# Mask rows of a deformable convolution: three DMAs of spaced rows become nine of adjacent rows

## The chip, the cores and the metric

One core of one Trainium2 chip runs the kernel. The metric is the device time of one execution in microseconds; lower is better. Three executions of the kernel before took 478.97, 479.03 and 476.39 us, a median of 478.97 us.

## The reference, cut to what matters

The input is x, 8 images of 16 x 16 pixels with 64 channels. A group norm and a deformable convolution are added to x; then tokens pass an attention and a mixture of 16 experts, which the change does not touch. Of the convolution this matters:

```python
om = (xdw @ om_w + om_b).reshape(n, h, w, G, KK * 3)      # G = 8 groups, KK = 9 taps
offset = om[..., :2 * KK].reshape(n, h, w, G, KK, 2)
mask = om[..., 2 * KK:]
...
sampled = ((1 - ty) * (1 - tx))[..., None] * v00 + ...     # bilinear, from value at y0, x0
out = jnp.einsum('nhwgkc,nhwgk->nhwgc', sampled, mask).reshape(n, h, w, c)
return out @ op_w
```

So each image needs, for each of 8 groups and 9 taps, two offsets and one mask value for each of 256 pixels.

## The kernel before, in words

The program has two stages, one after the other: `conv_stage` (line 92) and `token_stage`. The first ends with all engines meeting before the second begins. In `conv_stage` the engines each run their own program, and semaphores order them.

*Offsets and masks.* For one image, TensorE multiplies the depthwise convolution's result by `om_w` (line 283) in two halves: half 0 makes the blocks q = 0 and 1 of 120 rows x 256 pixels, half 1 the block q = 2. ScalarE copies them with their bias into `om_f` (`copy_offsets`, line 488, the copy in line 498) and counts `om_copied` once for each half. Each row of `om_f` is one group of one tap and kind: y offset, x offset or mask. Which row holds what is set on the host by `places` (line 1558), and `laid_out`, `om_w`, `om_b`, `kernel_at` and `sel` follow it. `MASK_ROWS` (line 48) puts the masks of the taps 3j, 3j + 1 and 3j + 2 into the same 8 rows of the three blocks, for j = 0 the rows 0, 8, ..., 56, for j = 1 the rows 1, 9, ..., 57, for j = 2 the rows 64, 71, ..., 113. `PLACE_ROWS` lists the rows left for the offsets.

*Tables.* The bilinear weights are made as products of a y part `a` and an x part `b`, each of 128 rows (16 y or x places of 8 groups) x 9 taps x 256 pixels. TensorE spreads the offsets over the 128 rows with `sel` (line 314), ScalarE takes the absolute value and the hat function (lines 520 and 532) in five pairs of taps: 0 and 1, 2 and 3, 4 and 5, 6 and 7, and 8 alone.

*Masks into `a`.* SyncE copies the mask rows of `om_f` into `mask`, 128 rows, each source row 16 times (`masks`, line 233, the DMA in line 238): three DMAs an image, one for each j, each of 8 source rows x 3 KB and 384 KB written. GpSimd multiplies `a` by `mask` pair by pair (`masked`, line 762, the product in line 768), after waiting for the DMAs that hold the pair's taps.

*Fill.* SyncE then copies `a` into `a_rep` (`fill`, line 241, the DMA in line 250): for each pair, as soon as GpSimd has counted it in `a_done`, four DMAs of 32 adjacent source rows, each row 4 times. That is 16 DMAs of 256 KB (runs of 2 KB) and 4 of 128 KB (runs of 1 KB) an image. `a_rep` has two buffers, one for each parity of the image.

*Sampling.* TensorE multiplies `b` with the values (line 373), VectorE multiplies the product by `a_rep` (lines 674 and 678, 18 products an image, the first of which waits for the first pair's fill), TensorE sums (line 393).

*Order.* SyncE's program is one queue in order: `masks(0)`, `fill(0)`, `masks(1)`, `fill(1)` and so on. `masks(n)` waits for both halves of `om_copied` of image n. ScalarE's `copy_offsets` for the next image overwrites `om_f`, so for half 0 it waits for all mask DMAs of the image before and for all five of GpSimd's products.

Of the kernel before, what the change touches and what calls it, by code (L numbers as in the profile page):

```python
# [31 lines left out]
P = 128  # L32
IMAGES, H, W, C = 8, 16, 16, 64
PIX = H * W
TT = IMAGES * PIX // P
TPI = PIX // P
GROUPS = 8
GC = C // GROUPS
TAPS = 9
# [4 lines left out]
QUADS = 3  # L44
SLABS = IMAGES // 2
SELS = 6
ROWS = 120
MASK_ROWS = [slice(0, 64, 8), slice(1, 64, 8), slice(64, 114, 7)]
PLACE_ROWS = {0: [r for r in range(64) if r % 8 > 1], 64: [r for r in range(64, 120) if r % 7 != 1 or r > 113]}
BANK = 512  # L50
PAIRS = (TAPS + 1) // 2
BATCHES = TAPS
# [7 lines left out]
def positive(value):  # L60

    return not isinstance(value, int) or value > 0


def count(eng, value):

    return value if isinstance(value, int) else eng.snap(value)
# [24 lines left out]
def conv_stage(nc, d, t_tok, pack, pack_in):  # L92


    with ExitStack() as ctx:
# [3 lines left out]
        def sem(name):  # L99
            return ctx.enter_context(nc.semaphore(name))  # L100

        keep = sb("keep", [P, KEEP_COLS])
        at = dict(zip(KEEP, columns(KEEP)))
# [8 lines left out]
        om_b = keep[:, at["om_b"]]  # L112
        kernel_at = keep[:, at["kernel_at"]]
        start = sb("start", [P, START_COLS])
        ahead = dict(zip(START, columns(START)))
        om_w = start[:, ahead["om_w"]].rearrange("p (q c) -> p q c", q=QUADS)
        sel_f = start[:, ahead["sel"]]
        grid_f = start[:, ahead["grid"]]
        sel = sb("sel", [P, SELS, P], F32R)
# [16 lines left out]
        om_f = sb("om_f", [P, QUADS, PIX])  # L136
# [30 lines left out]
        om_copied = sem("om_copied")  # L167
# [9 lines left out]
        a_hat = sem("a_hat")  # L177
        a_done = sem("a_done")
        b_done = sem("b_done")
        mask_in = [sem(f"mask_in{j}") for j in range(QUADS)]  # L180
        a_filled = [[sem(f"a_filled{k}_{h}") for h in range(2)] for k in range(PAIRS)]
        sampled = sem("sampled")
        weighted = sem("weighted")
# [27 lines left out]
        def outs(n, r):  # L211

            return len(REPS) * n + r - len(BY_DVE)

        def pair_taps(k):

            return slice(2 * k, min(2 * k + 2, TAPS))
# [7 lines left out]
        @block.sync  # L225
        def _(sp):
            sp.dma_start(x_turned[:, :, :, :].rearrange("p s y x -> p (s y x)"), d["x_turned"]).then_inc(x_in, 16)
            sp.dma_start(keep[:, :], d["keep"]).then_inc(keep_in, 16)
            sp.dma_start(start[:, :], d["start"]).then_inc(start_in, 16)
            sp.dma_start(t_tok[:, :, :], xview).then_inc(tokens_in, 16)  # L230
            sp.dma_start(pack[:, :], d["attention"]).then_inc(pack_in, 16)

            def masks(n):

                sp.wait_ge(om_copied, 2 * n + 2)
                for j in range(QUADS):
                    src = om_f[MASK_ROWS[j], :, :].rearrange("g q x -> g (q x)")
                    sp.dma_start(mask[:, QUADS * j:QUADS * (j + 1), :].rearrange("p q x -> p (q x)"),
                                 src.unsqueeze(1).broadcast_to([GROUPS, P // GROUPS, QUADS * PIX])).then_inc(mask_in[j], 16)

            def fill(n, par):

                used = count(sp, WPI * (n - 1))
                if positive(used):
                    sp.wait_ge(weighted, used)
                for k in range(PAIRS):
                    sp.wait_ge(a_done, PAIRS * n + k + 1)
                    for m in range(DUOS):
                        src = a[32 * m:32 * m + 32, pair_taps(k), :]
                        sp.dma_start(a_rep[par][:, m, pair_taps(k), :],  # L250
                                     src.unsqueeze(1).broadcast_to([32, 4, src.shape[1], PIX]))\
                          .then_inc(a_filled[k][m // 2], 16)

            masks(0)
            fill(0, 0)
            masks(1)
            fill(1, 1)
            with sp.Fori(1, IMAGES // 2) as it:
                for par in range(2):
                    masks(2 * it + par)  # L260
                    fill(2 * it + par, par)
# [209 lines left out]
        def _(act):  # L471
# [16 lines left out]
            def copy_offsets(half, n):  # L488
                act.wait_ge(om_ps, 2 * n + half + 1)
                if positive(2 * n + half - 1):  # L490
                    act.wait_ge(om_low, 2 * n + half - 1)
                if positive(n) and half == 0:
                    for j in range(QUADS):
                        act.wait_ge(mask_in[j], 16 * n)
                    act.wait_ge(a_done, PAIRS * n)
                bank = ps_m[:, :] if positive(n) else ps_t[0][:, half, :]
                for q in range(2 - half):
                    op = act.activation(om_f[0:ROWS, 2 * half + q, :], bank[0:ROWS, q * PIX:(q + 1) * PIX],  # L498
                                        ACT.Identity, bias=om_bias[0:ROWS, 2 * half + q:2 * half + q + 1])
                op.then_inc(om_copied, 1)  # L500
# [231 lines left out]
        @block.gpsimd  # L732
        def _(pool):
            pool.memset(minus_half[:, :], -0.5).then_inc(zeroed, 1)
            pool.memset(xpad[:, :, :, :], 0.0).then_inc(zeroed, 1)
            pool.wait_ge(zeroed, 2)
            pool.wait_ge(gn_steps, 5)
            pool.tensor_tensor(grstd[:, :], gvar_eps[:, :], minus_half[:, :], ALU.pow).then_inc(gn_pow, 1)

            def low_offsets(half, n):  # L740

                if half == 0 and positive(n):
                    pool.wait_ge(a_done, PAIRS * n)
                pool.wait_ge(om_high, 2 * n + half + 1)
                q = slice(2 * half, 2 + half)
                pool.tensor_tensor(om_r[64:ROWS, q, :], om_f[64:ROWS, q, :], om_r[64:ROWS, q, :].bitcast(F32),
                                   ALU.subtract).then_inc(om_low, 1)

            def tables(n, par, slab):

                pool.wait_ge(keep_in, 16)
                pool.wait_ge(om_low, 2 * n + 2)
                pool.wait_ge(v_done, slab + 1)
                if positive(WPI * (n - 1)):
                    pool.wait_ge(sampled, WPI * (n - 1))
                for j in range(DUO):
                    op = pool.tensor_tensor(vt[par][:, :, j, :, :].rearrange("p h y c -> p y h c"),
                                            v_sb[:, :, par, j, :].rearrange("p y (h c) -> p y h c", h=2),
                                            spread(spread(spread(rows[:, j], 1, H), 2, 2), 3, 4), ALU.mult)
                op.then_inc(vt_ready, 1)  # L760

            def masked(k, n, par):

                pool.wait_ge(a_hat, PAIRS * n + k + 1)
                for j in range(2 * k // QUADS, min(2 * k + 1, TAPS - 1) // QUADS + 1):
                    pool.wait_ge(mask_in[j], 16 * (n + 1))
                v = a[:, pair_taps(k), :]
                pool.tensor_tensor(v, v, mask[:, pair_taps(k), :], ALU.mult).then_inc(a_done, 1)  # L768

            def image(n, par, slab):  # L770
                low_offsets(0, n)
                low_offsets(1, n)
                tables(n, par, slab)
                for k in range(PAIRS):
                    masked(k, n, par)

            image(0, 0, 0)
            image(1, 1, 0)
            image(2, 0, 1)
            with pool.Fori(1, IMAGES // 2 - 1) as it:  # L780
                image(2 * it + 1, 1, it)
                image(2 * it + 2, 0, it + 1)
            image(IMAGES - 1, 1, SLABS - 1)
# [736 lines left out]
def shape_arrays(np):  # L1520
# [10 lines left out]
    at = np.arange(P)  # L1531
    for which in range(SELS):
        for part in (0, 64):
            sel[np.array(PLACE_ROWS[part])[8 * which + at // 16], which, at] = 1.0
        if which < 3:
            sel[ROWS, which], sel[ROWS + 1, which] = -(at % 16), 1.0
        else:
            sel[ROWS, which], sel[ROWS + 2, which] = -(at % 16), 1.0
# [3 lines left out]
    grid[ROWS + 2] = np.arange(W)[None, :]  # L1542
    kernel_at = np.zeros((P, QUADS), np.float32)
    for q in range(QUADS):
        for spots, tap, kind in places(q):
            kernel_at[spots, q] = (tap % 3 - 1, tap // 3 - 1, 0)[kind]

    select = np.zeros((P, EXPERTS // 2, 2, C), np.float32)
    for e in range(EXPERTS):
# [8 lines left out]
def places(q):  # L1558

    y, x, m = 1, 0, 2  # L1560
    spots = [(PLACE_ROWS[part][8 * (3 * at + r):8 * (3 * at + r + 1)], 3 * q + r, kind) for part in (0, 64)
             for at, kind in enumerate((y, x)) for r in range(3)]
    return spots + [(MASK_ROWS[j], 3 * j + q, m) for j in range(QUADS)]


def laid_out(inputs, np):
# [6 lines left out]
    om_w = np.zeros((C, QUADS, P), om.dtype)  # L1573
    om_b = np.zeros((P, QUADS), bias.dtype)
    for q in range(QUADS):
        for spots, tap, kind in places(q):
            j = 2 * TAPS + tap if kind == 2 else 2 * tap + kind
            om_w[:, q, spots] = om[:, :, j]
            om_b[spots, q] = bias[:, j]
    op = f["L0_conv_op_w"].reshape(DUOS, DUO, 2, 4, C).transpose(0, 2, 1, 3, 4)  # L1580
    op_w = np.zeros((DUOS, 32, C), op.dtype)
    op_w[:, 0:16] = op.reshape(DUOS, 16, C)
# [50 lines left out]
```

## Time and profile before

| | us |
|---|---|
| median of three executions | 478.97 |
| the profiled execution's own time | 478.97 |
| its span in the trace | 477.1 |
| TensorE busy in the span (modelled) | 406.5 |
| VectorE busy | 331.4 |
| ScalarE busy | 237.9 |
| GpSimd busy | 136.3 |

Busy times are sums of instructions' durations. A matmul's end is modelled, so a busy TensorE is not TensorE at its peak. The DMA share is the mean busy share of 16 DMA engines. A wait is idle time of an engine, named by what ended it. SPq is SyncE's queue of DMA issues: a piece there lasts from the first issue of a run of equal ones to the end of the last, not to the landing of the data.

### The profile page before, as it was taken

Reading aid. Unit: us, or ns where it says so; the run is one execution under the profiler, and the core shown is the slowest. Engines: PE = TensorE matmul, PEld = TensorE weight load, DVE = VectorE, ACT = ScalarE, POOL = GpSimd, SP = SyncE. Lnnn points to the kernel's source line nnn. Section 1 sums busy time; section 2 is a strip of 40 time slices with the busy share of each in tenths; the row PEclk is TensorE's granted clock in tenths of the full one; section 3 lists DMA queues with packets and bytes.
Section 4 is the critical chain, followed back from the end, with each engine's and each line's share of the span. In section 5 each row is a group of like instructions: output and inputs, shape, how many; then the busy total and the mean of one; then the engine's idle time right before and its main releaser. Section 6 shows DMA issues by size and latency. Waiting matters only on the chain. (4 is left out here: it accounts for less than half of the span.)

```text
span 477.1 us, 9502 instructions
## 1 busy us (share of the span) xinstructions
PE 406.5 (85%) x3188; PEld 222.6 (47%) x3188; DVE 331.4 (69%) x725; ACT 237.9 (50%) x528; POOL 136.3 (29%) x172
## 2 busy tenths in 40 slices
PE   0739989799999899998969745899999999999995
PEld 0612343332433324332323234776676767777673
DVE  3417978569886498876957845668696967768653
ACT  3543544335544256353530034567767676776752
POOL 2242160421503315133040044223332323223322
PEclk9967999979999599998987955589999999999998
DMA  7178687796976968869789060000000000000000
GB/s 215 31 181 222 154 217 209 159 247 143 231 210 154 237 155 218 217 140 229 170 201 239 14 264 1 0 3 0 2 3 11 2 0 3 12 0 3 12 0 13
DMA packets 31672, 53.94 MB, mean 113 GB/s; under 512 B 7056, under 2 KB 11280, under 8 KB 31376
## 3 DMA queue, kind: packets, MB, share of 16 engines
q1 hardware_dynamic: 31632, 53.43, 43.7%
q8 instruction: 22, 0.36, 0.3%
q14 instruction: 18, 0.15, 0.1%
HBM read 5.71 MB, written 0.52 MB: 13 GB/s over the span
## 5 line engine op out<-in xcount | busy, mean ns | idle before, releaser
L674 DVE TENSOR_TENSOR prod<-ps_t,a_rep 128x1024 f32<-128x1024 f32 x128 | 152.6, 1219 | 56.3 <-DMA a_rep<-a 31.4
L768 POOL TENSOR_TENSOR a<-a,mask 128x512 f32<-128x512 f32 (+1 forms) x40 | 46.5, 1179 | 140.2 <-DMA mask<-om_f 125.6
L373 PE MATMUL ps_t<-b,vt 32*128 32x512 f32 x512 | 80.4, 700 | 6.3 <-DVE prod L674 6.2
L393 PE MATMUL ps_d<-prod,keep 128*32 128x512 f32 x512 | 73.1, 645 | 1.2 <-DVE prod L674 0.9
L1222 POOL TENSOR_TENSOR total<-total,share 128x256 f32<-128x256 f32 x56 | 40.9, 730 | 87.6 <-DVE share L1116 87.3
L1100 DVE TENSOR_TENSOR hidden<-ps_h,gated 128x256 f32<-128x256 f32 x128 | 51.4, 415 | 4.0 <-ACT gated L1315 2.4
L1315 ACT ACTIVATE gated<-ps_h 128x256 f32<-128x256 f32 x128 | 47.8, 387 | 8.2 <-PE ps_h L1435 1.9
L520 ACT ACTIVATE a<-ps_m 128x512 f32<-128x512 f32 x28 | 16.7, 598 | 58.8 <-PE ps_m L314 58.8
L1435 PE MATMUL ps_h<-xf,w_h 128*128 128x256 f32 x128 | 44.1, 344 | 2.0 <-ACT gated L1315 2.0
L1116 DVE TENSOR_TENSOR share<-ps_yf,factor 128x256 f32<-128x256 f32 x56 | 23.7, 423 | 30.9 <-issue 12.8
L1309 ACT ACTIVATE factor<-ps_yf 128x256 f32<-128x256 f32 x64 | 24.6, 385 | 37.9 <-PE ps_yf L1470 37.9
L1470 PE MATMUL ps_yf<-hidden,w 128*64 128x256 f32 x256 | 42.2, 409 | 0.0
L314 PEld LDWEIGHTS ps_m<-om_r,sel 128*128 128x128 f32 x128 | 19.5, 192 | 48.3 <-issue 32.1
L373 PEld LDWEIGHTS ps_t<-b,vt 32*128 32x128 f32 x512 | 21.7, 197 | 34.2 <-DVE prod L674 20.1
L1435 PEld LDWEIGHTS ps_h<-xf,w_h 128*128 128x128 f32 x128 | 25.0, 195 | 27.0 <-issue 21.5
L1435 PE MATMUL ps_h<-xf,w_l 128*128 128x256 f32 x128 | 37.0, 289 | 0.0
L1444 PE MATMUL ps_h<-xf,w_h 128*128 128x256 f32 x128 | 36.6, 287 | 0.0
L1444 PE MATMUL ps_h<-xf,w_l 128*128 128x256 f32 x128 | 36.6, 286 | 0.0
L314 PE MATMUL ps_m<-om_r,sel 128*128 128x256 f32 x128 | 32.6, 337 | 0.0
L283 PE MATMUL ps_m<-conv,start 64*128 64x256 f32 x42 | 14.7, 461 | 19.3 <-ACT om_f L498 16.7
L520 ACT ACTIVATE b<-ps_m 128x512 f32<-128x512 f32 x28 | 16.7, 597 | 28.7 <-PE ps_m L314 28.7
L1466 PE MATMUL ps_yf<-dispatch,select 128*128 128x256 f32 x64 | 23.8, 372 | 5.8 <-DVE t_tok L1122 3.3
(149 smaller groups left out, 641.9 us busy)
## 6 DMA issues: line engine op xcount, KB each, us to landing
a_rep<-a SPq DMA_DIRECT2D x128, 256.0 KB, 4.9
mask<-om_f SPq DMA_DIRECT2D x24, 384.0 KB
a_rep<-a SPq DMA_DIRECT2D x32, 128.0 KB, 3.2
w_f<-in_w SPq DMA_DIRECT2D x2, 1024.0 KB, 5.8
start<-in_start SPq DMA_DIRECT2D x1, 960.0 KB, 7.5
x_turned<-in_x_turned SPq DMA_DIRECT2D x1, 512.0 KB, 3.5
t_tok<-in_x SPq DMA_DIRECT2D x1, 512.0 KB, 8.7
w<-in_w SPq DMA_DIRECT2D x1, 512.0 KB, 7.6
```

What stands on the lines that cost most here:

```text
L314: mm = pe.matmul(bank[:, s * PIX:(s + 1) * PIX], sel[:, tap % 3 + 3 * axis, :], om_r[:, tap // 3, :], start=True, stop=True)
L373: mm = pe.matmul(out, vt[par][r, v % 2, :, :, :].rearrange("p j y c -> p (j y c)"), b[par][r, pair_taps(v // 2), :].rearrange("p t x -> p ...
L393: mm = pe.matmul(ps_d[r, :], fold[:, v % 2, :], p, start=v == 0, stop=False, skip_group_check=True)
L520: act.activation(dst[:, pair_taps(k), :].rearrange("p t x -> p (t x)"), ps_m[:, :], ACT.Abs)\
L674: dve.tensor_tensor(p[:, :, :], t[:, :, :], a_rep[par][:, ms, pair_taps(v // 2), :].rearrange("p m t x -> p m (t x)"), ALU.mult).then_inc( ...
L768: pool.tensor_tensor(v, v, mask[:, pair_taps(k), :], ALU.mult).then_inc(a_done, 1)
L1100: dve.tensor_tensor(hidden[u % 4][:, :], ps_h2[u % 2][:, 0:PIX], gated[u % 4][:, :], ALU.mult)\
L1222: pool.tensor_tensor(sums[:, :], sums[:, :], share[p % 2][:, :], ALU.add).then_inc(added, 1)
L1315: act.activation(gated[u % 4][:, :], ps_h1[u % 2][:, 0:PIX], ACT.Silu).then_inc(silu_done, 1)
L1435: mm = pe.matmul(ps_h1[u % 2][:, 0:PIX], w[:, e, :], tokens, start=first, stop=not first)
L1444: mm = pe.matmul(ps_h2[u % 2][:, 0:PIX], w[:, e, :], tokens, start=first, stop=not first)
L1470: mm = pe.matmul(ps_y[64 * k:64 * k + 64, :], w3[:, u % EXPERTS, :], hidden[u % 4][:, :], start=True, stop=True)
```

## The change

Taps get their own mask rows: the tap t lies in block t // 3, in 8 adjacent rows that begin at 48, 56 or 112 for t % 3 = 0, 1 or 2. The offsets take the rows 0 to 47 and 64 to 111. SyncE issues one DMA for each tap (8 source rows x 1 KB, each 16 times, 128 KB written), nine an image. The semaphores `mask_in` count by pairs of taps instead of by j; SyncE waits for half 0 before the taps 0 to 5 and for half 1 before the taps 6 to 8; GpSimd's product for a pair waits for that pair's DMAs alone; ScalarE's copy of half 0 waits for the pairs 0 to 2 of the image before, that of half 1 for the pairs 3 and 4.

```diff
-MASK_ROWS = [slice(0, 64, 8), slice(1, 64, 8), slice(64, 114, 7)]
-PLACE_ROWS = {0: [r for r in range(64) if r % 8 > 1], 64: [r for r in range(64, 120) if r % 7 != 1 or r > 113]}
...
-        mask_in = [sem(f"mask_in{j}") for j in range(QUADS)]
+        mask_in = [sem(f"mask_in{k}") for k in range(PAIRS)]
...
+        def mask_rows(k):
+
+            return [(tap, tap // 3, (48, 56, 112)[tap % 3]) for tap in range(2 * k, min(2 * k + 2, TAPS))]
+
+        def masks_in(k, images):
+
+            return 16 * len(mask_rows(k)) * images
...
             def masks(n):
 
-                sp.wait_ge(om_copied, 2 * n + 2)
-                for j in range(QUADS):
-                    src = om_f[MASK_ROWS[j], :, :].rearrange("g q x -> g (q x)")
-                    sp.dma_start(mask[:, QUADS * j:QUADS * (j + 1), :].rearrange("p q x -> p (q x)"),
-                                 src.unsqueeze(1).broadcast_to([GROUPS, P // GROUPS, QUADS * PIX])).then_inc(mask_in[j], 16)
+                halves = [count(sp, 2 * n + half + 1) for half in range(2)]
+                for k in range(PAIRS):
+                    if k in (0, 3):
+                        sp.wait_ge(om_copied, halves[k // 3])
+                    for tap, q, row in mask_rows(k):
+                        src = om_f[row:row + GROUPS, q, :]
+                        sp.dma_start(mask[:, tap, :], src.unsqueeze(1).broadcast_to([GROUPS, P // GROUPS, PIX]))\
+                          .then_inc(mask_in[k], 16)
...
-                if positive(n) and half == 0:
-                    for j in range(QUADS):
-                        act.wait_ge(mask_in[j], 16 * n)
-                    act.wait_ge(a_done, PAIRS * n)
+                if positive(n):
+                    for k in (range(3) if half == 0 else range(3, PAIRS)):
+                        act.wait_ge(mask_in[k], masks_in(k, n))
+                    if half == 0:
+                        act.wait_ge(a_done, PAIRS * n)
...
                 pool.wait_ge(a_hat, PAIRS * n + k + 1)
-                for j in range(2 * k // QUADS, min(2 * k + 1, TAPS - 1) // QUADS + 1):
-                    pool.wait_ge(mask_in[j], 16 * (n + 1))
+                pool.wait_ge(mask_in[k], masks_in(k, n + 1))
...
-            sel[np.array(PLACE_ROWS[part])[8 * which + at // 16], which, at] = 1.0
+            sel[part + 8 * which + at // 16, which, at] = 1.0
...
-    spots = [(PLACE_ROWS[part][8 * (3 * at + r):8 * (3 * at + r + 1)], 3 * q + r, kind) for part in (0, 64)
-             for at, kind in enumerate((y, x)) for r in range(3)]
-    return spots + [(MASK_ROWS[j], 3 * j + q, m) for j in range(QUADS)]
+    spots = [(part + 8 * (3 * at + r), 3 * q + r, kind) for part in (0, 64) for at, kind in enumerate((y, x))
+             for r in range(3)]
+    return spots + [(row, 3 * q + r, m) for r, row in enumerate((48, 56, 112))]
```

The other lines of the diff fit `kernel_at`, `om_w` and `om_b` to these rows.

## Rows read from the trace of the kernel before

**Rows 1.** The page's 40 slices of 11.9 us, DMA alone.
```profile
DMA  7178687796976968869789060000000000000000
GB/s 215 31 181 222 154 217 209 159 247 143 231 210 154 237 155 218 217 140 229 170 201 239 14 264 1 0 3 0 2 3 11 2 0 3 12 0 3 12 0 13
```

**Rows 2.** Timeline at the stage boundary: start us, duration us, engine, line, operation.
```profile
275.98 0.29 DVE L687 TENSOR_TENSOR t_tok<-ps_m,t_tok 128x128 f32<-128x128 f32 x1 [3.04 <-PE ps_m L305]
276.56 0.82 SPq L967 DMA_DIRECT2D w_f<-in_w  x2
```

**Rows 3.** Timeline of SyncE's queue: images 0, 1, 2 and 7.
```profile
19.16 4.08 SPq L238 DMA_DIRECT2D mask<-om_f  x3
26.38 23.00 SPq L250 DMA_DIRECT2D a_rep<-a  x20
49.43 3.92 SPq L238 DMA_DIRECT2D mask<-om_f  x3
56.71 23.40 SPq L250 DMA_DIRECT2D a_rep<-a  x20
80.37 4.01 SPq L238 DMA_DIRECT2D mask<-om_f  x3
...
232.21 3.98 SPq L238 DMA_DIRECT2D mask<-om_f  x3
```

**Rows 4.** Mask DMAs: issue time ns min/median/max (line 238), and sizes of issues.
```profile
L238 SPq DMA_DIRECT2D mask<-om_f x24: 609/642/2676, 19.2 to 233.6; - x24
...
mask<-om_f SPq DMA_DIRECT2D x24, 384.0 KB
```

**Rows 5.** Windows: stretch, us, busy of each engine, granted clock, DMA share, GB/s.
```profile
3.00:4.00 1.00, 0.00 (x0) 0.00 (x0) 0.00 (x0) 0.00 (x0) 0.00 (x0) 1.00 0.97 343
22.00:26.00 4.00, 2.34 (x12) 2.14 (x11) 2.23 (x5) 3.90 (x8) 0.92 (x1) 1.00 0.48 101
55.30:58.00 2.70, 2.29 (x18) 0.46 (x10) 2.70 (x3) 1.42 (x5) 1.28 (x1) 1.00 0.49 99
62.00:80.40 18.40, 16.68 (x246) 7.19 (x246) 13.24 (x14) 7.89 (x16) 4.99 (x7) 1.00 0.87 222
84.00:88.00 4.00, 4.00 (x37) 1.78 (x37) 3.65 (x5) 1.98 (x5) 1.28 (x1) 1.00 0.48 101
110.04:140.65 30.61, 29.51 (x339) 11.83 (x338) 26.74 (x29) 15.04 (x30) 8.53 (x9) 1.00 0.79 197
```

**Rows 6.** Waits from 40 to 262 us: us in total, times, longest.
```profile
POOL a L768 <- DMA mask<-om_f: 118.1, 20, 17.0
DVE prod L674 <- PE ps_t L373: 21.9, 34, 2.3
DVE prod L674 <- DMA a_rep<-a: 21.4, 11, 4.6
...
SPq L250 <- POOL a L768: 22.1, 9, 3.3
```

**Rows 7.** Timeline of GpSimd, image 1: its mask products.
```profile
55.40 1.28 POOL L768 TENSOR_TENSOR a<-a,mask 128x512 f32<-128x512 f32 x1 [15.68 <-DMA mask<-om_f]
59.58 2.71 POOL L768 TENSOR_TENSOR a<-a,mask 128x512 f32<-128x512 f32 x2 [2.90 <-DMA mask<-om_f]
63.16 1.97 POOL L768 TENSOR_TENSOR a<-a,mask 128x512 f32<-128x512 f32 x2 [0.87 <-DMA mask<-om_f]
```

**Rows 8.** Timeline of ScalarE: the offsets' copies, images 0 and 2.
```profile
17.27 0.84 ACT L498 ACTIVATE om_f<-ps_t,om_bias 120x256 f32<-120x256 f32 x2 [3.33 <-PE ps_t L283]
18.67 0.46 ACT L498 ACTIVATE om_f<-ps_t,om_bias 120x256 f32<-120x256 f32 x1
...
67.12 0.47 ACT L498 ACTIVATE om_f<-ps_m,om_bias 120x256 f32<-120x256 f32 x1
```

**Rows 9.** Timeline of TensorE: eight sampling matmuls in two images; granted clock by windows.
```profile
37.01 2.09 PE L373 MATMUL ps_t<-b,vt 32*128 32x512 f32 x8
261.88 1.14 PE L373 MATMUL ps_t<-b,vt 32*128 32x512 f32 x8 [0.31 <-DVE prod L674]
...
37.00:38.00 1.00, 1.00 (x5) 0.51 (x8) 0.00 (x0) 0.85 (x2) 0.87 (x1) 0.50 0.76 229
```

**Rows 10.** Timeline of VectorE: the first products of images 0 and 7.
```profile
33.83 1.23 DVE L674 TENSOR_TENSOR prod<-ps_t,a_rep 128x1024 f32<-128x1024 f32 x1 [9.53 <-DMA a_rep<-a]
246.42 1.22 DVE L674 TENSOR_TENSOR prod<-ps_t,a_rep 128x1024 f32<-128x1024 f32 x1 [4.34 <-DMA a_rep<-a]
```

More of the change, by code:

```diff
@@ L1544, in shape_arrays @@
     for q in range(QUADS):
-        for spots, tap, kind in places(q):
-            kernel_at[spots, q] = (tap % 3 - 1, tap // 3 - 1, 0)[kind]
+        for row, tap, kind in places(q):
+            kernel_at[row:row + 8, q] = (tap % 3 - 1, tap // 3 - 1, 0)[kind]
     select = np.zeros((P, EXPERTS // 2, 2, C), np.float32)
@@ L1575, in laid_out @@
     for q in range(QUADS):
-        for spots, tap, kind in places(q):
+        for row, tap, kind in places(q):
             j = 2 * TAPS + tap if kind == 2 else 2 * tap + kind
-            om_w[:, q, spots] = om[:, :, j]
-            om_b[spots, q] = bias[:, j]
+            om_w[:, q, row:row + 8] = om[:, :, j]
+            om_b[row:row + 8, q] = bias[:, j]
     op = f["L0_conv_op_w"].reshape(DUOS, DUO, 2, 4, C).transpose(0, 2, 1, 3, 4)
```

## The prediction, made before the result was known

> **What bounds the kernel now.** I read the page's slices first, then the stage boundary, the queue of the engine that issues the DMAs, the waits, and last the bytes moved in chosen stretches.
>
> The slices show two programs in a row: DMA engines busy for 24 of 40 slices, then nearly idle [rows 1]. The first part is the convolution. Its last instruction ends at 276.3 us, and the second stage's first DMA issue follows at 276.56 [rows 2]. Nothing of the second stage runs earlier, so a change in the convolution's length moves the end by the same amount; the second stage's 200 us are not touched.
>
> Inside the convolution the reader should follow SyncE's queue [rows 3]. It issues three mask DMAs, then twenty a_rep DMAs, and starts the next image's masks 0.05 to 0.5 us after the last a_rep issue. From 49.43 to 232.21 us that is six images, 30.46 us each. Issuing is not what costs: the least time of a mask issue is 0.609 us [rows 4], so three cost 1.8 us. The rest is a queue that is full. What fills it is told by the rates [rows 5]. With masks alone in flight (22 to 26 us, 84 to 88 us) the DMA share is 0.48 of 16 engines, which is 7.7 engines, and 101 GB/s flow (0.49 and 99 GB/s at 55.3 to 58 us): 13.1 GB/s for each engine. The mask source has a leading size of 8 rows, and eight engines work. In the a_rep stretch the share is 0.87 and 222 GB/s flow, 15.9 GB/s for each engine. While inputs arrive from HBM it is 0.97 and 343 GB/s, 22.1 GB/s for each. So the eight mask engines wait at their source, not for themselves.
>
> One image's masks are 3 DMAs of 384 KB [rows 4], 1.18 MB; at 101 GB/s that is 11.7 us. The eight engines that carry them carry their half of the a_rep bytes as well, and each a_rep DMA lands only when they are through. 11.7 us of masks and the 18.4 us stretch of a_rep make 30.1 of the 30.46 us. That sum is the convolution's cycle, and the others wait for it: from 40 to 262 us VectorE waits 21.4 us for a_rep and GpSimd waits 118.1 us for masks [rows 6]; the three mask DMAs are used at 55.40, 59.58 and 63.16 us, some 4 us apart [rows 7].
>
> **What the change does, part by part.** Three DMAs of 8 rows x 3 KB, each row copied 16 times, become nine of 8 rows x 1 KB. Bytes stay at 1.18 MB an image, the leading size stays 8, the runs fall to a third. Most of all the source rows move. Before, one DMA reads rows 0, 8, ..., 56 (or 1, 9, ..., 57, or 64, 71, ..., 113). After, each reads eight adjacent rows: 48 to 55, 56 to 63 or 112 to 119, three times each.
>
> - *Earlier start.* SyncE now waits for the first offsets copy before six of the nine masks. In image 0 the first copy ends at 18.11 us and the second at 19.13 [rows 8], and SyncE issued at 19.16 [rows 3]: 1.0 us is gained once. In later images the copies are long done (67.6 us for masks issued at 80.37 [rows 3, 8]), so the wait costs and gains nothing there.
> - *Waits by pair.* GpSimd needs two 128 KB taps for its first pair instead of a 384 KB DMA. But SyncE issues in order: the first a_rep DMA stands behind all nine masks in the queue. An earlier mask product has nobody who could use it. SyncE's own wait for GpSimd, 22.1 us in nine pieces [rows 6], vanishes into the longer issuing of masks; it lay beside the mask transfer already. Worth 0.
> - *Six more issues an image.* At 0.609 us [rows 4] nine issues cost 5.5 us, less than the transfer; hidden by the full queue. ScalarE's regrouped waits are for masks of the image before, which GpSimd had consumed: 0.
> - *Other row places.* The selection matrices and weights change in value alone; no instruction of TensorE, ScalarE or GpSimd is added: 0.
> - *The transfer itself.* The trace shows no DMA whose source is eight adjacent rows, so I bound it. Kindest: eight engines run as fast as with inputs from HBM, 8 x 22.1 = 177 GB/s, 6.7 us, 5.0 us less an image. Nearest unchanged: 101 GB/s, 11.7 us, no difference. Unkindest: a_rep DMAs read 32 adjacent rows each and reach 222 GB/s; if what limits them is shared by neighbours, eight adjacent rows carry a quarter, 55.5 GB/s. One tap of 131 KB then takes 2.36 us and nine take 21.3 us, 9.6 us more.
>
> The a_rep row is nearest in kind (adjacent rows, runs of 1 or 2 KB, each copied several times), so I start from its price. But I don't charge it for all nine. The engines do not come to the masks together: they finish their a_rep parts one after another, and each engine reads the same relative row of all nine DMAs, which lie in three separate places. With engines that share a slow place evenly, one that comes first is served alone for a while, leaves first by a multiple of its lead, and reads the next place alone. Once they are spread over two places or more, each place feeds fewer engines, as now. I charge four taps at 2.36 us and five at the present rate (131 KB / 101 GB/s = 1.30 us): 9.4 + 6.5 = 15.9 us, 4.2 us more than 11.7. The ends for the range remain 6.7 and 21.3.
>
> **The sum.** Eight images x 4.2 = 33.6, less 1.0 at the start: +32.6 us. The engines that do the masks have no slack in the cycle, and the first a_rep of every image, image 0 included, stands behind its masks, so all eight count. The profiled execution took 478.97 us (span 477.1 and 1.9 around it), which is also the median of the runs shown. 478.97 + 32.6 = 511.6, so 512 us.
>
> What is late next: nothing new for long. VectorE and TensorE wait some 4 us longer at each image's start. TensorE's granted clock was 0.50 after such a wait, where eight sampling matmuls took 2.09 us against 1.14 at full clock [rows 9]; the slower first matmuls lie inside a cycle that DMA has stretched to 34.7 us, against 26.7 us of VectorE's and 29.5 us of TensorE's time in a cycle of now [rows 5]. I charge nothing for it.
>
> **Rivals.**
>
> *A: the adjacent rows cost their full price in all nine DMAs.* The engines stay together, because the queue lets no engine run ahead. For it: a mask issue that found the queue full took 2.676 us [rows 4], so only about two mask DMAs stand in the queue at once. Against: two are enough to part the engines. Price: 8 x 9.6 - 1.0 = +75.8, 555 us. The Trainium skill, page "SBUF — State Buffer", section "Door 1: The DMA port swizzle", says that DMA bandwidth goes by the ports that the partitions reach, four neighbours (and those 32 further) sharing one of about 27 GB/s. By it eight adjacent rows reach two ports and 54 GB/s, rows 0, 8, ..., 56 four ports and 109 GB/s; the trace agrees on the second with 101 GB/s, no row shows the first, and the sum by it is this rival's.
>
> *B: no difference.* The rate belongs to the eight engines or the eight rows, wherever these lie: 101 GB/s, 11.7 us, -1.0 us in all; with up to 1.5 us an image for shorter runs, 478 to 490 us. For it: three stretches of masks all show 0.48 to 0.49 and near 100 GB/s. Against: 13.1 GB/s for each engine beside 22.1 from HBM says that the source's place matters.
>
> *C: faster.* The nine DMAs spread the engines over three places from their first tap, and short runs interleave better: 6.7 us of masks, 5.0 less. It decides once the masks take under 11.7 us, and it pays only what VectorE waits for: 21.4 us between 40 and 262 us [rows 6] and 6.0 of the 9.53 us at image 0's first product [rows 10], at most 27. VectorE's waits for TensorE's sampling, 21.9 us in the same stretch [rows 6], would take some of it over; I take -20, 459 us. Against it: the a_rep DMAs, which could spread as well, run at 15.9 and not at 22.1 GB/s an engine.
>
> **Chances.** Forecast (1.5 to 7.5 us more an image, 490 to 538 us): 0.52. A (538 to 562): 0.25. B (478 to 490): 0.15. C: 0.08. About 1% is what a measurement of this kernel can tell from no change, 474.2 to 483.8 us. Half of B lies in it (0.08), the other half is slower; so slower 0.52 + 0.25 + 0.07 = 0.84, same 0.08, faster 0.08. Leaving out C, half of B and the top of A, 0.2 in all, the range is 483 to 558 us.
>
> **What would show it.** In the profile of the changed kernel: SyncE's cycle from mask issue to mask issue near 34.7 us (30.5 for B, 40 for A); in a stretch of masks alone the share still near 0.48 but 60 to 90 GB/s (101 for B, 55 for A, over 130 for C); VectorE's wait for a_rep at each image's start up by about 4 us; GpSimd's first mask product earlier after the issue, the first a_rep later; the second stage unchanged at 200 us. I am wrong if the share with masks alone is not near one half, if the cycle grows and the rate does not fall, or if the second stage moves.

## The result, and the profile after

The changed kernel takes 499.5 us (median), the kernel before 478.8; the ratio is 1.0444, 95% interval 1.038 to 1.0509. The forecast was slower, 512 us, with a range of 483 to 558: the direction holds, the size is too large. The profiled execution after took 497.56 us (span 495.8), 18.6 us more than the profiled execution before.

First SyncE's queue after, from its timeline (start us, duration us, engine, line, operation, count), images 0, 1, 2 and 7:

```profile
17.99 11.45 SPq L247 DMA_DIRECT2D mask<-om_f  x9
29.49 21.36 SPq L259 DMA_DIRECT2D a_rep<-a  x20
50.89 11.29 SPq L247 DMA_DIRECT2D mask<-om_f  x9
62.23 21.18 SPq L259 DMA_DIRECT2D a_rep<-a  x20
83.67 10.84 SPq L247 DMA_DIRECT2D mask<-om_f  x9
...
249.50 11.62 SPq L247 DMA_DIRECT2D mask<-om_f  x9
```

The first masks are issued 1.2 us earlier than before (17.99 against 19.16 [rows 3]; 1.0 was expected). From there on it loses: six cycles from 50.89 to 249.50 us are 33.10 us each, against 30.46. The nine mask issues last 11.3 us where the three lasted 3.9, so the first a_rep issue stands 11.34 us after the first mask issue, not 7.28 [rows 3]. The twenty a_rep issues then take 21.2 us instead of 23.4. Over images 1 to 6 the means are +4.23 and -1.59 us, together the 2.64 us of a cycle. The queue is held at the pace of the transfer: the median mask issue takes 1.25 us, the least 0.619 us (min/median/max in ns):

```profile
L247 SPq DMA_DIRECT2D mask<-om_f x72: 619/1250/1847, 18.0 to 259.9; - x72
```

The DMA engines together are not busy for longer in the longer cycle. Over these six cycles their share falls from 0.78 to 0.72, which is 23.8 us a cycle as a mean of the 16 engines, before and after; what was added is idle time. The windows of the six cycles, before and after:

```profile
49.43:232.21 182.78, 168.56 (x1549) 64.95 (x1552) 141.87 (x142) 83.23 (x162) 51.52 (x54) 0.94 0.78 195
50.89:249.50 198.61, 173.17 (x1544) 66.11 (x1536) 140.76 (x141) 82.48 (x160) 51.65 (x54) 0.91 0.72 179
```

Next some windows of masks alone in the changed kernel; the last three columns are granted clock, DMA share and GB/s:

```profile
54.00:60.00 6.00, 5.49 (x50) 2.32 (x46) 6.00 (x7) 2.67 (x7) 2.02 (x2) 1.00 0.43 103
86.00:92.00 6.00, 6.00 (x50) 2.31 (x50) 5.67 (x6) 2.96 (x7) 1.35 (x2) 1.00 0.46 104
152.00:158.00 6.00, 6.00 (x52) 2.11 (x50) 5.60 (x5) 3.08 (x7) 1.28 (x1) 1.00 0.44 96
...
59.00:63.00 4.00, 3.63 (x24) 1.50 (x23) 3.24 (x4) 2.75 (x5) 2.48 (x2) 1.00 0.44 103
```

In these stretches about 100 GB/s flow, as before [rows 5]; the forecast of 60 to 90 missed. Only the start is slower. In the third microsecond after the first mask issue 48 to 53 GB/s flow, in each of the eight images, and about 100 from the fifth on. That third microsecond in images 1 and 2:

```profile
52.89:53.89 1.00, 0.75 (x12) 0.16 (x8) 1.00 (x3) 1.00 (x2) 0.00 (x0) 1.00 0.41 53
85.67:86.67 1.00, 1.00 (x14) 0.46 (x9) 1.00 (x2) 0.13 (x2) 0.00 (x0) 1.00 0.41 49
```

The window from 59 to 63 us tells why a_rep is late: 8.1 to 12.1 us after the first mask issue there are still only masks. Before, in the same part of the cycle, a_rep already ran beside the last masks:

```profile
58.00:62.00 4.00, 3.76 (x36) 1.86 (x36) 4.00 (x6) 2.04 (x5) 2.42 (x2) 1.00 0.82 218
```

GpSimd's products of image 1 after, from its timeline, and VectorE's first product of image 2:

```profile
56.90 1.27 POOL L777 TENSOR_TENSOR a<-a,mask 128x512 f32<-128x512 f32 x1 [17.53 <-DMA mask<-om_f]
59.26 1.29 POOL L777 TENSOR_TENSOR a<-a,mask 128x512 f32<-128x512 f32 x1 [1.09 <-DMA mask<-om_f]
61.81 1.27 POOL L777 TENSOR_TENSOR a<-a,mask 128x512 f32<-128x512 f32 x1 [1.26 <-DMA mask<-om_f]
64.38 1.26 POOL L777 TENSOR_TENSOR a<-a,mask 128x512 f32<-128x512 f32 x1 [1.30 <-DMA mask<-om_f]
```
```profile
100.59 1.23 DVE L684 TENSOR_TENSOR prod<-ps_t,a_rep 128x1024 f32<-128x1024 f32 x1 [5.47 <-DMA a_rep<-a]
```

From the second pair on, a pair's two taps come every 2.5 us, 1.25 us for a tap. The first product starts 6.0 us after the first issue, as before (55.40 for 49.43 [rows 3, 7]), though it needs 256 KB now and 384 KB then: it did not get earlier. The slow first microsecond is the likely reason; no run isolates it. VectorE's waits from 40 us to the end of the convolution rise from 21.4 us [rows 6] to twice that, about 3 us more an image where 4 were expected:

```profile
DVE prod L684 <- DMA a_rep<-a: 42.7, 13, 8.2
```

The second stage begins at 295.73 us and takes 200 us, as it did.

### The profile page after: what moved, and what is told of

Same layout as the page of the kernel before. It is cut to its first block and busy times, and to the rows that moved or that the text cites. A ratio compares the mean times of both kernels' runs of the same rounds, so it can differ in the third digit from the quotient of the medians.

```text
span 495.8 us, 9559 instructions
## 1 busy us (share of the span) xinstructions
PE 409.9 (83%) x3188; PEld 223.2 (45%) x3188; DVE 331.0 (67%) x725; ACT 238.3 (48%) x528; POOL 136.7 (28%) x172
## 5 line engine op out<-in xcount | busy, mean ns | idle before, releaser
L382 PE MATMUL ps_t<-b,vt 32*128 32x512 f32 x512 | 81.7, 710 | 13.8 <-DVE prod L684 13.6
L402 PE MATMUL ps_d<-prod,keep 128*32 128x512 f32 x512 | 74.3, 655 | 2.7 <-DVE prod L684 2.5
L1444 PEld LDWEIGHTS ps_h<-xf,w_h 128*128 128x128 f32 x128 | 24.7, 193 | 26.6 <-issue 21.2
L1475 PE MATMUL ps_yf<-dispatch,select 128*128 128x256 f32 x64 | 23.8, 371 | 5.8 <-DVE t_tok L1131 3.3
```

The costliest lines, as they stand in the source:

```text
L382: mm = pe.matmul(out, vt[par][r, v % 2, :, :, :].rearrange("p j y c -> p (j y c)"), b[par][r, pair_taps(v // 2), :].rearrange("p t x -> p ...
L402: mm = pe.matmul(ps_d[r, :], fold[:, v % 2, :], p, start=v == 0, stop=False, skip_group_check=True)
L1444: mm = pe.matmul(ps_h1[u % 2][:, 0:PIX], w[:, e, :], tokens, start=first, stop=not first)
L1475: pe.matmul(ps_f, select[:, p % DUETS, :], dispatch[:, PIX * n:PIX * (n + 1)], start=True, stop=True)
```

## The experiments

Times are medians; the kernel before, run beside them, took 476 to 480 us. "Cycle" is the mean of six, from image 1's first mask issue to image 7's.

| run | DMAs an image | mask rows | cycle us | time us |
|---|---|---|---|---|
| before | 3 | 8 (7) apart | 30.46 | 478.8 |
| after | 9 | adjacent | 33.10 | 499.5 |
| e1_nine_spaced | 9 | 8 (7) apart | 29.65 | 471.1 |
| e2_three_adjacent | 3 | adjacent | 39.73 | 562.9 |
| e5_same_rows_in_turn | 9 | adjacent, three DMAs each | 40.50 | 560.0 |
| e6_nine_by_four | 9 | 4 apart | 27.71 | 456.0 |
| e9_three_by_four | 3 | 4 apart | 27.75 | 455.5 |
| e3_fill_between | 9 | adjacent, a_rep between | 34.13 | 506.5 |
| e4_late_fill | 3 | 8 (7) apart, a_rep late | 34.08 | 508.6 |
| e7_nine_spaced_early | 9 | 8 (7) apart, issued early | 29.64 | 474.8 |
| e8_by_four_early | 9 | 4 apart, issued early | 27.13 | 453.3 |
| e10_old_waits | 9 | adjacent, old product waits | 32.89 | 500.6 |

Since masks alone showed no lower rate in the changed kernel, the first theory was order: nine issues hold the queue and a_rep goes late. Its rival was place: eight adjacent rows are read slowly. The first four runs set one against the other.

**e1_nine_spaced.** The changed kernel with the old rows, 0, 8, ..., 56 and 1, 9, ..., 57 and 64, 71, ..., 113:

```diff
-            return [(tap, tap // 3, (48, 56, 112)[tap % 3]) for tap in ...]
+            return [(tap, tap // 3, MASK_ROWS[tap % 3]) for tap in ...]
```

> The changed kernel, its nine DMAs an image kept, but the three sets of mask rows put back to 0, 8, ..., 56 and 1, 9, ..., 57 and 64, 71, ..., 113. Order theory (the nine issues hold SyncE's queue until 11.3 us after the first one, so the first a_rep DMA goes some 4 us later than before; rows do not matter): SyncE's cycle stays at 33.1 us, time 497 to 502 us. Place theory (eight adjacent rows are read more slowly): cycle back to 30.5 to 31 us, time 478 to 483 us.

Measured 471.1 us, ratio to before 0.9813 (0.9772 to 0.9855): not only back, but 1.9% faster than before. Only the rows differ from the changed kernel, so its slowness comes from them. The order theory falls in this form: nine issues cost nothing where the rows are spaced. Timeline and windows of this run:

```profile
48.44 7.51 SPq L249 DMA_DIRECT2D mask<-om_f  x9
55.99 22.18 SPq L261 DMA_DIRECT2D a_rep<-a  x20
78.44 7.61 SPq L249 DMA_DIRECT2D mask<-om_f  x9
```
```profile
80.50:84.50 4.00, 4.00 (x34) 0.93 (x26) 3.67 (x4) 2.18 (x6) 1.32 (x2) 1.00 0.48 132
```

Nine issues now pass in 7.5 us, while 128 to 132 GB/s flow at the same share of 0.48.

**e2_three_adjacent.** The kernel before with other rows:

```diff
-MASK_ROWS = [slice(0, 64, 8), slice(1, 64, 8), slice(64, 114, 7)]
+MASK_ROWS = [slice(48, 56), slice(56, 64), slice(112, 120)]
```

> The kernel before, its three DMAs of 384 KB an image kept, but their rows put to 48 to 55, 56 to 63 and 112 to 119. Order theory: nothing changes, cycle 30.5 us, time 477 to 481 us, masks alone at 101 GB/s. Place theory: masks alone well under 101 GB/s (55 GB/s if all engines stay together), cycle 36 to 40 us, time 520 to 555 us. A version between: with three long DMAs the engines have fewer chances to part over the three places than with nine short ones, so that place costs here though it did not in the changed kernel.

Measured 562.9 us, ratio 1.175 (1.1707 to 1.1794), above even the range of the place theory. Windows of two images:

```profile
63.00:70.00 7.00, 6.61 (x58) 2.43 (x56) 7.00 (x9) 3.55 (x8) 0.00 (x0) 1.00 0.46 51
103.00:110.00 7.00, 7.00 (x54) 2.31 (x54) 6.34 (x6) 3.69 (x9) 0.00 (x0) 1.00 0.47 56
```

Half the engines are busy as before and carry half the bytes. Place costs 84 us with three DMAs and 28 us with nine (499.5 - 471.1).

**e3_fill_between.** The changed kernel with SyncE's order altered:

```diff
-                    masks(2 * it + par)
-                    fill(2 * it + par, par)
+                masks(n, range(3))
+                for k in range(PAIRS):
+                    fill(n, par, [k])
+                    if k < 2:
+                        masks(n, [3 + k])
```

> The changed kernel, but SyncE issues the four a_rep DMAs of the first pair right after six masks, those of the second pair after two more, and the others after the ninth. Order theory: the first a_rep DMA goes about 7.5 us after the first mask issue instead of 11.3, cycle 30 to 31 us, time 474 to 482 us. Place theory or a price of nine short transfers in themselves: the mask engines need as long as in the changed kernel, cycle stays near 33, time 495 to 502 us.

Measured 506.5 us, 7 us above the changed kernel and above both forecasts; the ratios to the kernel before, 1.053 and 1.044, have intervals that just overlap. The first a_rep issue came 7.1 us after the first mask issue, as wanted, and gained nothing. Waits from 40 us to the convolution's end:

```profile
ACT om_f L514 <- POOL a L783: 48.0, 7, 16.1
PE ps_m L298 <- ACT om_f L514: 43.4, 7, 15.1
```

The masks of the pairs 3 and 4 now stand behind a_rep DMAs, GpSimd's last product comes late, ScalarE may not overwrite the offsets before it, and TensorE stands still 43.4 us (18.8 in the changed kernel). The wait was moved, not removed.

**e4_late_fill.** The kernel before, masks untouched, a_rep held back:

```diff
-                    sp.wait_ge(a_done, PAIRS * n + k + 1)
+                    sp.wait_ge(a_done, PAIRS * n + max(k, 2) + 1)
```

> The kernel before, but SyncE waits for GpSimd's third product of the image before the first a_rep DMA. The masks are untouched. Order theory: the first a_rep DMA goes some 13 us after the first mask issue instead of 7.3, nearly as late as in the changed kernel or later, cycle 33 to 35 us, time 497 to 512 us. Place theory: the a_rep DMAs on the eight mask engines stand behind the masks anyway and land as before, cycle 30.5 to 31 us, time within 1% of 479 us.

Measured 508.6 us, ratio 1.0596 (1.0552 to 1.0639), as the order theory said. The first a_rep issue stands 12.6 us after the first mask issue (66.87 for 54.26), 5.3 later than before, and the cycle is 3.6 us longer. So a late a_rep alone costs 0.68 us for each us; in the changed kernel 2.64 for 4.23 us is 0.62. In the changed kernel, lateness is how the price is paid; e1 says that place is what causes it.

**e5_same_rows_in_turn.** The changed kernel with the taps 3j to 3j + 2 in the same rows (SyncE waits for both halves first; ScalarE's copy of half 0 waits for all masks of the image before, which the products it already waits for have consumed):

```diff
-            return [(tap, tap // 3, (48, 56, 112)[tap % 3]) for tap in ...]
+            return [(tap, tap % 3, (48, 56, 112)[tap // 3]) for tap in ...]
```

> The changed kernel, its nine DMAs of adjacent rows kept, but the taps laid out so that three DMAs in a row read the same eight rows (48 to 55 three times, then 56 to 63, then 112 to 119); SyncE waits for both offset copies first, about 1 us once. Theory that place costs and that the changed kernel escapes most of it because engines part over the three places: they can't here, masks alone fall to 55 to 75 GB/s, cycle 37 to 41 us, time 530 to 565 us. Rival, that nine short DMAs are quick in themselves wherever they read: 497 to 505 us as the changed kernel.

Measured 560.0 us, ratio 1.1701 (1.1636 to 1.1766). The same nine short DMAs of the same rows, in another sequence, cost 60 us more than the changed kernel; short DMAs as such are not quick. Nor is lateness the whole price here: the first a_rep issue comes 16.8 us after the first mask issue, in e2 10.8, and the cycle is only 0.8 us longer than that of e2. Where all masks are slow, the slow transfer itself costs most.

```profile
59.50 16.95 SPq L247 DMA_DIRECT2D mask<-om_f  x9
76.50 23.04 SPq L259 DMA_DIRECT2D a_rep<-a  x20
```
```profile
62.00:74.00 12.00, 10.28 (x84) 4.21 (x84) 8.29 (x10) 5.21 (x11) 2.55 (x2) 1.00 0.43 58
```

Share 0.43 and 58 GB/s here, 0.43 to 0.46 and some 100 GB/s in the changed kernel, which goes to another place with each DMA. That the engines part over the places is the reading that was tested and held, and the changed kernel's slow start fits it: about 50 GB/s while all engines read the first place, 100 afterwards. No view shows single engines.

**e6_nine_by_four.** As e1, with other rows:

```diff
+MASK_ROWS = [slice(0, 32, 4), slice(1, 32, 4), slice(64, 96, 4)]
```

> The changed kernel with the mask rows 0, 4, ..., 28 and 1, 5, ..., 29 and 64, 68, ..., 92: four apart instead of adjacent, and closer together than the eight apart of the run with spaced rows (471 us). If a place is a block of four neighbours (with the block 32 rows on), the eight rows lie in eight places and no two engines share one: masks alone over 130 GB/s, cycle 28 to 29.5 us, time 455 to 468 us. If it is the span of rows that counts, they lie closer and it is slower than with eight apart: 471 to 490 us.

Measured 456.0 us, ratio 0.9511 (0.9446 to 0.9575). Eight rows in a span of 29 are read faster than eight in a span of 57: it is not the span. A place as e6's expectation has it, a block of four rows together with the block 32 rows on, fits all runs: the rows 0, 4, ..., 28 lie in eight places, the rows 0, 8, ..., 56 in four and eight adjacent rows in two.

```profile
46.35 6.00 SPq L249 DMA_DIRECT2D mask<-om_f  x9
52.39 21.22 SPq L261 DMA_DIRECT2D a_rep<-a  x20
```
```profile
48.00:52.00 4.00, 3.71 (x28) 1.20 (x28) 4.00 (x6) 2.54 (x6) 1.55 (x2) 1.00 0.50 160
75.50:79.50 4.00, 4.00 (x32) 1.24 (x28) 3.54 (x4) 2.07 (x4) 1.92 (x2) 1.00 0.55 188
```

**e7_nine_spaced_early and e8_by_four_early.** e1 and e6 with the next image's masks issued before the last pair's a_rep DMAs:

```diff
+                fill(n, par, range(PAIRS - 1))
+                if more:
+                    masks(n + 1)
+                fill(n, par, [PAIRS - 1])
```

> The run with nine DMAs of spaced rows (471 us), but SyncE issues the next image's masks ahead of the last pair's four a_rep DMAs instead of behind them. If the time from the first mask issue to the first a_rep issue is what the cycle pays for, part of it is now covered by the last pair's a_rep transfer: cycle 28.3 to 29.2 us instead of 29.8, time 458 to 467 us. If the eight mask engines are busy throughout, order can give nothing: 469 to 473 us.

> Both of the last two: rows four apart and the next image's masks ahead of the last pair's a_rep DMAs. If the two gains are separate: cycle 26.5 to 28.5 us, time 443 to 460 us. If VectorE and TensorE become the bound first (29.5 us of modelled TensorE time in a cycle of the kernel before): no better than the better of the two alone.

e7 measured 474.8 us and a cycle of 29.64 us, that of e1 (29.65): nothing gained, and 3.7 us above e1 in time, outside both forecasts. A new wait for a_rep turned up at ScalarE, which may not overwrite the last tap of `a` before the last pair is copied:

```profile
ACT a L543 <- DMA a_rep<-a: 29.7, 6, 6.4
```

e8 measured 453.3 us, ratio 0.9468 (0.9409 to 0.9527), the fastest of all and faster than both kernels; its interval overlaps that of e6, so the early issue is not shown to add anything.

**e9_three_by_four.** The kernel before with the rows of e6.

> The kernel before, its three DMAs of 384 KB kept, with the mask rows 0, 4, ..., 28 and 1, 5, ..., 29 and 64, 68, ..., 92. If splitting into nine gains only because engines part over places, nothing is left to gain where every engine has its own place: three DMAs cost as little as nine (456 us), 453 to 462 us. If nine short DMAs with waits by pair gain in themselves, three are slower here as well, by the 8 us that lie between 479 and 471 us with rows eight apart: 460 to 470 us.

Measured 455.5 us, ratio 0.9556 (0.9488 to 0.9623); e6 has 456.0. Where each engine has a place of its own, three long and nine short DMAs cost the same time. Their rates with masks alone differ: in the stretch from 2.5 to 6 us after the first mask issue 129 to 140 GB/s in six images (164 and 189 in the others), in e6 159 to 196. Windows of this run:

```profile
49.60:53.00 3.40, 3.13 (x28) 0.92 (x26) 3.33 (x5) 2.41 (x5) 0.91 (x1) 1.00 0.52 161
77.40:80.80 3.40, 3.40 (x32) 1.13 (x24) 2.81 (x4) 1.72 (x4) 0.82 (x1) 1.00 0.51 130
```

That the time is the same fits an a_rep that starts equally early: 6.3 us after the first mask issue here, where it waits for GpSimd's first product, and 6.2 in e6. Splitting gains 8 us with rows eight apart, 63 us with adjacent rows and nothing here.

**e10_old_waits.** The changed kernel, GpSimd waiting about as before:

```diff
-                pool.wait_ge(mask_in[k], masks_in(k, n + 1))
+                for j in {0: (0, 1), 1: (2,), 3: (3, 4)}.get(k, ()):
+                    pool.wait_ge(mask_in[j], masks_in(j, n + 1))
```

> The changed kernel, but GpSimd waits as it did before: for four taps before its first product (three were needed before), for all six taps of the first half before the second, and for all nine before the fourth. If the waits by pair are worth nothing because the first a_rep DMA stands behind nine mask issues, the time stays within 1% of the changed kernel, 495 to 504 us. If they carry some of the time, the first a_rep DMA goes later: 505 to 525 us.

Measured 500.6 us, against 499.5; the ratios to the kernel before, 1.051 and 1.044, have intervals that overlap widely. No gain from the waits by pair shows.

## Why the prediction was right or wrong, point by point

The direction was right, and the time lies in the range. That it came near is in part luck: the slow transfer was charged far too high, and a late a_rep, charged at nothing, stood in for part of it. One of the signs of being wrong that the prediction named did come: the cycle grew from 30.46 to 33.10 us, and but for its first microseconds the rate did not fall.

- *What bounds the kernel.* Right in this: only the convolution grew, by the growth of SyncE's cycle, and the mask source is what its engines wait for. With other rows and nothing else changed, masks alone go from 101 GB/s to 129 to 189 GB/s (e9) or 51 to 56 (e2). Not borne out is that the cycle grows because the mask engines, without slack, are busy for longer: the mean of the 16 engines shows the same busy time a cycle and more idle time (no view shows the eight by themselves). The 18.4 us in the sum of 30.1 were a stretch chosen to begin at 62 us; a_rep had run beside the masks from 58 us on.
- *Earlier start.* Right: 1.2 us for 1.0.
- *Waits by pair, 0.* Right for the waits (e10). The step beside it, that the first product would come earlier after the issue, missed: 6.0 us in both.
- *Six more issues, 0.* Right for the issuing itself: e6 and e9 differ by 0.5 us. Wrong for this kernel was that the full queue hides them; it holds back what stands behind them.
- *The transfer, +4.2 us an image.* The mechanism fits the trace, the size does not. The forecast charged four taps at 2.36 us before the engines part and five at 1.30. Measured are 48 to 53 GB/s in the third microsecond and about 100 GB/s from the fifth on: about one tap at the full price and eight at some 1.3 us, which I estimate at 1 us an image instead of 4.2. In its place stands what the sum left out. Before, the three masks left SyncE's queue after 3.9 us and a_rep ran beside the last of them; nine issues at the pace of the transfer keep the queue for 11.3 us, so a_rep starts 4.23 us later and is 1.59 us shorter: +2.64 us. I had put SyncE's vanishing wait down as worth nothing because it lay beside the transfer; what lay beside the transfer was also the start of a_rep.
- *The sum.* Six cycles give 15.8 of the 18.6 us between the two profiled executions, image 0, the last image and the early start the rest.
- *Rival A, full price.* Not this kernel, but its price was that of two others: 555 us forecast, 562.9 (e2) and 560.0 us (e5) measured, with 51 to 58 GB/s where 55.5 had been worked out from the a_rep rows. From the runs, 101 GB/s in four places is 25 GB/s for each, and 51 to 58 in two places 26 to 29. By about 27 GB/s a port, the figure of the Trainium skill, page "SBUF — State Buffer", section "Door 1: The DMA port swizzle", I estimate 54 GB/s for eight adjacent rows; these runs agree. By its map rows four apart lie on eight ports; 160 GB/s at a share of 0.50 in e6, 20 GB/s for each of eight engines, fit one engine on each.
- *Rival B, no difference by place.* Falls: e2 changes rows alone. That the changed kernel shows B's rate of about 100 GB/s for most of its masks is two effects that offset each other, slower places and engines spread over more of them.
- *Rival C, engines parted from the first tap.* Half right: they part after about one tap, which is why the price was below the forecast, but over places that adjacent rows share by fours they only come back to 100 GB/s. With rows eight apart nine DMAs are faster than three (e1). How much of that is parting stays open, since by the same map the rows 64, 71, ..., 113 lie in seven places and the other two sets in four.

Open stays how the engines order themselves in the queue, since no view separates them, how the changed kernel's 2.64 us split between its slow first tap and the longer queue, and what bounds the 27.1 to 27.8 us cycle of the fastest runs; TensorE, modelled as busy for 159.2 of the 166.3 us of six cycles of e6, is the first candidate.

## What to carry to other kernels

When a DMA spreads few source rows over many, choose the rows so that each engine reads its own block of four partitions, counting the block 32 partitions on as the same one (the rows 0, 8, ..., 56 lie in eight blocks, but only four by this count): here the rows alone moved the time from 455 to 563 us with the same bytes, DMAs and engines (e9 and e2). Where rows must share blocks, let consecutive DMAs read different ones. And before a stretch of one queue is lengthened, ask which transfer behind it now starts beside what: a queue that is emptied at the pace of a transfer delays everything behind it.

## What the runs showed of the hardware that had not been expected

Nine DMAs of 128 KB cost no more than three of 384 KB (456.0 and 455.5 us). The nine issues hold SyncE's queue for 6.0 us (e6) and the three for 2.6 (e9), but in e9 the first a_rep DMA then waits for GpSimd's first product, and goes 6.3 us after the first mask issue, in e6 6.2. The Trainium skill, page "DMA: Bandwidth & Descriptors", section "Rules for kernel authors", advises to coalesce small transfers; at this size no run shows a gain from it, and with adjacent rows the three long ones took 63 us more. Rate with masks alone by source rows, at DMA shares of 0.42 to 0.56: adjacent, the same rows three times in turn 51 to 58 GB/s; adjacent, other rows with each DMA 96 to 104 after the start; eight apart 101 in three DMAs and 128 to 132 in nine; four apart 129 to 189 in three and 159 to 196 in nine.
